# The opening of a fused transformer block is folded into the first pass over the row maxima

### Which function is being tuned?

```python
xn = layernorm(x)
# attention, 16 heads of 8, with ALiBi and a causal mask
q, k, v = xn @ Wq + bq, xn @ Wk + bk, xn @ Wv + bv
s = q @ k.T / sqrt(8) - slope[h] * (t - 1 - arange(t))     # then causal
attn = softmax(s) @ v @ Wo + bo
# mixture of 8 experts of width 512, the best 2 for each token
top_vals, top_idx = top_k(xn @ Wr, 2)
ffn = sum over the 2 of softmax(top_vals) * (silu(xn @ Wg) * (xn @ Wu)) @ Wd / sqrt(12)
out = x + attn + ffn
```

### What was edited?

- Only batches 0 and 1 are projected ahead of the first max pass. Batch 0 goes in halves of 512 tokens, and group 0 is loaded as soon as a half of its parts is stored. The 18 pieces of TensorE work of batches 2 and 3 are put between the chunks of the first max pass; their parts are split by GpSimd in groups 0 to 3 and stored in groups 2 and 4.
- VectorE normalises with a moments instruction (`bn_stats`) and one operation per tile; the squares on ScalarE go. ScalarE takes the logits and values out of PSUM; the bias of v is added where GpSimd copies the values.
- Batch 0's parts of k are stored through GpSimd's own DMA queue. The fixed rows of the stacks are written as 32 full rows and issued by ScalarE behind the first square root.
- The nine padding transfers go to groups 0, 1 and 3, each time behind the second half's maxima. The routing is cut into single VectorE operations, one behind every fourth chunk from group 0 on; its two counting matmuls run in group 2; the scatters start in group 5, straight from the normalised rows, without a staging copy. The expert weights are loaded from group 5 on instead of group 1.
- Some buffers share memory in another way, to make room.

The core of the diff:

```diff
+LATE_PIECES = (0, 1, 4, 5, 6, 8, 9, 12, 13, 16, 17, 20, 21, 22, 24, 25, 28, 29)
...
+COUNT_GROUP, COUNT_AT = 2, 4
+SCATTER_FROM = 5
+SCATTERS_AFTER = {3: 4, 8: 1, UNITS - 1: 1}
+MORE_SCATTERS_TO = SCATTER_FROM + 4
+PADS_IN = {0: range(0, 3), 1: range(3, 6), 3: range(6, 9)}
+assert PAD_LOADS == 9
+LATER_SPLITS = {2: 2, 4: 3}
+WEIGHTS_FROM = 5
...
+            for hf in range(2):
+                sp.wait_ge(s_part3[0], hf + 1)
+                store_split(0, 0, slice(hf * HALF, (hf + 1) * HALF), s_q_first[hf])
+            sp.wait_ge(s_fixed, 4 * 16)
+            for hf in range(2):
+                sp.wait_ge(s_q_first[hf], 5 * 16)
+                sp.wait_ge(s_k_first[hf], PARTS * 16)
+                load(0, hf)
+            for hf in range(2):
+                load(1, hf)
+            def store_later_split(b):
+                for s in range(2):
+                    sp.wait_ge(s_part3[s], 2 + b)
+                    store_split(b, s, slice(0, T), s_split[b])
+            store_later_split(1)
...
+                for i in PADS_IN.get(g, ()):
+                    sp.dma_start(slots[i * PAD * P:(i + 1) * PAD * P, :].rearrange("(j p) c -> p j c", p=P),
+                                 padrow[:, :, :]).then_inc(s_padded, 16)
+                if g in LATER_SPLITS:
+                    store_later_split(LATER_SPLITS[g])
...
+            mine = k_split[0:NHG].rearrange("g h r t -> (g h) r t")
+            for hf in range(2):
+                cols = slice(hf * HALF, (hf + 1) * HALF)
+                pool.wait_ge(s_part3[1], hf + 1)
+                for k in range(PARTS):
+                    nc.gpsimd.dma_start(mine[:, k * HD:(k + 1) * HD, cols], split[0][:, 1, k, cols]
+                                        ).then_inc(s_k_first[hf], 16)
...
+            def scatter(k):
+                r, n = divmod(k, NT)
+                if k == NT:
+                    pool.wait_ge(s_scatter[0], NT * 16)
+                    nc.gpsimd.tensor_copy(xn[:, :, C:ROW], meta[:, :, 1, 0:2]).then_inc(s_second, 1)
+                    pool.wait_ge(s_second, 1)
+                pool.indirect_dma_start(slots[:, :], bass.IndirectOffsetOnAxis(ap=slot_of[:, n, r:r + 1], axis=0),
+                                        xn[:, n, :], None).then_inc(s_scatter[r], 16)
...
-                nc.scalar.activation(sq, xn[:, b * T:(b + 1) * T], ACT.Square).then_inc(s_sq, 1)
...
+            def take_first(hf, s):
+                cols = slice(hf * HALF, (hf + 1) * HALF)
+                act.wait_ge(s_qk_ps, 2 * hf + s + 1)
+                for dst in (full[0][s][:, cols], split[0][:, s, 0, cols]):
+                    nc.scalar.activation(dst, ps[:, banks_of(0, 1 + s)[hf], :], ACT.Identity, bias=affine[s][0],
+                                         scale=affine[s][1]).then_inc(s_qk, 1)
...
+            deviations(0, 0, 1)
+            for par in range(2):
+                for stacks, fixed in ((qs, fixed_q), (ks, fixed_k)):
+                    act.dma_start(stacks[par][ROW_ONE:ROW_ONE + ROWS_FIXED, :, :, :].rearrange("r f h t -> r (f h t)")
+                                  .bitcast(u16), fixed).then_inc(s_fixed, 16)
+            act.wait_ge(s_wqk, 4 * 16)
+            nc.scalar.mul(bias_q_scaled[:, :], bias_qk[:, 0:1], HD ** -0.5).then_inc(s_bias, 1)
+            copy_tokens(0)
+            act.wait_ge(s_bias, 1)
+            for s in range(2):
+                take_first(0, s)
+            deviations(1, 1, 2)
+            for s in range(2):
+                take_first(1, s)
+            copy_logits(0)
+            take_values(0)
+            copy_tokens(1)
+            copy_logits(1)
+            deviations(2, 2, B)
+            for s in range(2):
+                take_later(1, s)
+            take_values(1)
...
+                copy_tokens(b)
+                copy_logits(b)
+                for s in range(2):
+                    take_later(b, s)
+                take_values(b)
+                if b == 2:
+                    negate_maxima(0, 0)
...
-                dve.wait_ge(s_x[b % 2], 16 * (b // 2 + 1))
-                link(nc.vector.tensor_reduce(inv, tiles(xb[b % 2]), AX.X, ALU.add))
-                link(nc.vector.tensor_scalar(t, inv, 1.0 / C, None, ALU.mult))
-                mine = tiles(xn[:, b * T:(b + 1) * T])
-                nc.vector.tensor_tensor(mine, tiles(xb[b % 2]), col(t), ALU.subtract).then_inc(s_xc, 1)
-                dve.wait_ge(s_sq, b + 1)
-                link(nc.vector.tensor_reduce(inv, tiles(sq), AX.X, ALU.add))
-                nc.vector.tensor_scalar(var, inv, 1.0 / C, EPS, ALU.mult, ALU.add).then_inc(s_var, 1)
-                dve.wait_ge(s_var, b + 1)
-                dve.wait_ge(s_std, b + 1)
-                link(nc.vector.reciprocal(r, std))
-                link(nc.vector.tensor_tensor(t, r, r, ALU.mult))
-                link(nc.vector.tensor_tensor(t, t, var, ALU.mult))
-                link(nc.vector.tensor_scalar(t, t, -0.5, 1.5, ALU.mult, ALU.add))
-                link(nc.vector.tensor_tensor(t, t, r, ALU.mult))
-                nc.vector.tensor_tensor(mine, mine, col(t), ALU.mult).then_inc(s_xn, 1)
...
+            def measure(b):
+                for j in range(BT):
+                    if b == 0 and j % QT == 0:
+                        dve.wait_ge(s_x_first[j // QT], 16)
+                    if b and j == 0:
+                        dve.wait_ge(s_x[b], 16)
+                    last = nc.vector.bn_stats(moments[:, b * BT + j, :], xb[b][:, j * C:(j + 1) * C])
+                link(last)
...
+            def normalise(b):
+                for j in range(BT):
+                    n = b * BT + j
+                    last = nc.vector.tensor_scalar(xn[:, n, 0:C], xb[b][:, j * C:(j + 1) * C], mean[:, n:n + 1],
+                                                   r[:, n:n + 1], ALU.subtract, ALU.mult)
+                last.then_inc(s_xn, 1)
...
+            measure(0)
+            variances(0, 0, 1)
+            scales(0, 0, 1)
+            normalise(0)
+            measure(1)
+            variances(1, 1, 2)
+            for s in range(2):
+                split_first(0, s)
+            scales(1, 1, 2)
+            normalise(1)
+            for s in range(2):
+                split_first(1, s)
+            for b in range(2, B):
+                measure(b)
+            variances(2, 2, B)
+            scales(2, 2, B)
+            for b in range(2, B):
+                normalise(b)
...
+                    if i % 4 == 2:
+                        settled()
+                        next(choosing if g < COUNT_GROUP else placing, None)
+                    if (g, i) == (COUNT_GROUP, COUNT_AT):
+                        take_counts()
...
+            def later_pieces():
+                for b in range(2, B):
                     for i in range(2):
-                        last = nc.tensor.matmul(ps[:, 2 + 2 * s + i, :], w[:, :],
-                                                xt[b % 2][:, i * HALF:(i + 1) * HALF], start=True, stop=True)
-                    last.then_inc(s_qk_ps, 1)
-                if b:
-                    pe.wait_ge(s_v, 2 * b)
-                for j in range(BT):
-                    last = nc.tensor.matmul(ps[:, 6 + j // 4, (j % 4) * P:(j % 4 + 1) * P],
-                                            xt[b % 2][:, j * P:(j + 1) * P], wv_sb[:, :], start=True, stop=True)
-                last.then_inc(s_v_ps, 1)
-            pe.wait_ge(s_mask, 1)
-            pe.wait_ge(s_ones, 1)
-            nc.tensor.matmul(ps[:, 0, 0:NT * E], before_sb[:, :], mask_bf[:, :], start=True, stop=True)
-            nc.tensor.matmul(ps[:, 1, 0:NT * E], ones_bf[:, :], mask_bf[:, :], start=True, stop=True
-                             ).then_inc(s_count, 1)
+                        transpose_tokens(b, i)
+                        yield
+                    route(b)
+                    yield
+                    for s in range(2):
+                        for i in range(2):
+                            project(b, s, i)
+                            yield
+                    for i in range(2):
+                        value(b, i)
...
-            pe.wait_ge(s_qk, 4 * B)
-            pe.wait_ge(s_v, 2 * B)
+            pe.wait_ge(s_qk, projected(1, 1))
+            pe.wait_ge(s_v, 4)
+            pieces = later_pieces()
             for i in range(FILLS):
                 chunk(0, i)
+                if i in LATE_PIECES:
+                    next(pieces)
...
-            pe.wait_ge(s_meta, 1)
+            pe.wait_ge(s_qk, projected(B - 1, 1))
+            pe.wait_ge(s_v, 2 * B)
...
```

More of the change, by code:

```diff
@@ L221, in build @@
         wd_sb = weights[:, 2 * E * HID:3 * E * HID]
[L222 to L225, removed]
+        xb = [weights[:, b * T:(b + 1) * T] for b in range(B)]
+        xt = [weights[:, 4 * T:5 * T], attn[:, 0:T]]
+        full = [[weights[:, at:at + T] for at in (5 * T, 6 * T)], xb[0:2]]
         rest = [weights[:, 7 * T:8 * T], weights[:, 8 * T:9 * T]]
@@ L246, in build @@
         bo_row = sb("bo_row", [P, C])
```

(237 more changed lines are left out.)

328 lines of the change are left out of this document (143 added, 185 removed).

### What does the profiler show before the change?

How to read it: one execution, slowest core, us unless ns; L and a number is a source line. 1 busy time by engine, 2 the same in 40 slices (tenths; PEclk the granted TensorE clock), 3 DMA queues, 4 the chain that set the end, 5 groups by cost and what they waited for, 6 DMA issues and landing times.

```text
span 774.6 us, 17771 instructions
## 1 busy us (share of the span) xinstructions
PE 702.5 (91%) x5610; PEld 434.4 (56%) x5611; DVE 591.3 (76%) x1773; ACT 436.6 (56%) x892; POOL 327.7 (42%) x625
## 2 busy tenths in 40 slices
PE   2973599999999999999999999998899999999980
PEld 2552134444444444444444443543699999999980
DVE  5697999888888988988988898882456666666645
ACT  3542037877777776777777777678543333333330
POOL 2354025543653563464456356447123333333330
PEclk9976559999999999999999999999999999999995
DMA  7779932145224324413211211203122222222218
GB/s 158 167 197 273 195 60 58 41 104 114 66 67 108 85 51 105 108 34 102 74 48 44 69 53 41 65 16 121 18 46 50 51 51 45 50 49 50 51 34 325
DMA packets 114493, 66.74 MB, mean 86 GB/s; under 512 B 65804, under 2 KB 102924, under 8 KB 114428
## 3 DMA queue, kind: packets, MB, share of 16 engines
q1 hardware_dynamic: 99596, 50.12, 27.7%
q10 hardware_dynamic: 10512, 6.89, 4.2%
q0 software_dynamic: 4320, 8.92, 3.5%
HBM read 41.30 MB, written 24.19 MB: 85 GB/s over the span
## 4 chain that ended last, share of the span: by engine, by line
PE 74%; DVE 9%; DMA 6%; issue 3%; ACT 3%; POOL 3%; SPq 1%; POOLq 0%; ACTq 0%; DVEq 0%
PE ps L1230 16%; PE ps L1084 15%; PE ps L1131 15%; PE ps L1113 14%; PE ps L1240 8%; PE ps L1142 2%; DMA ks<-alibi_parts 2%; DMA vall<-routed 2%; DMA qs<-mt 1%; DVE mx L926 1%; POOL prob_sb L599 1%; DVE junk L921 1%; ACT prob_sb L700 1%; PE ps L1049 1%; PE ps L1212 1%
## 5 line engine op out<-in xcount | busy, mean ns | idle before, releaser
L700 ACT ACTIVATE prob_sb<-ps 128x512 f32<-128x512 f32 (+1 forms) x608 | 307.4, 577 | 106.8 <-PE ps L1113 81.4
L921 DVE CUSTOM_DVE_ANT_0 junk<-ps,causal_sb 128x256 bf16<-128x256 f32 (+3 forms) x512 | 218.5, 486 | 40.2 <-PE ps L1084 37.4
L1084 PE MATMUL ps<-ks,qs 99*128 99x512 bf16 (+3 forms) x768 | 233.2, 341 | 9.9 <-DVE mx L921 7.6
L1113 PE MATMUL ps<-qs,ks 127*128 127x128 bf16 (+4 forms) x1152 | 226.0, 275 | 3.7 <-DMA qs<-mt 2.2
L926 DVE TENSOR_REDUCE mx<-ps 128x1 f32<-128x512 f32 x256 | 157.2, 681 | 7.0 <-PE ps L1084 5.7
L599 POOL TENSOR_SCALAR_AFFINE_SELECT prob_sb<-prob_sb 128x512 f32<-128x512 f32 x128 | 79.5, 633 | 188.6 <-ACT prob_sb L700 188.6
L1131 PE MATMUL ps<-prob_sb,vs 128*32 128x512 f32 (+3 forms) x1536 | 156.8, 496 | 0.6 <-POOL prob_sb L599 0.3
L1084 PEld LDWEIGHTS ps<-ks,qs 99*128 99x128 bf16 x768 | 70.8, 99 | 125.9 <-DVE mx L921 37.5
L1113 PEld LDWEIGHTS ps<-qs,ks 102*128 102x128 bf16 (+1 forms) x1152 | 101.6, 98 | 69.7 <-ACT prob_sb L700 10.5
L1230 PE MATMUL ps<-row_t,prob_sb 128*128 128x128 f32 x1136 | 138.4, 275 | 1.1 <-DVE row_t L974 1.1
L1230 PEld LDWEIGHTS ps<-row_t,prob_sb 128*128 128x128 f32 x1136 | 132.5, 192 | 1.3 <-issue 1.3
(11 more groups left out here) (133 smaller groups left out, 499.1 us busy)
## 6 DMA issues: line engine op xcount, KB each, us to landing
qs<-q_split SPq DMA_DIRECT2D x96, 96.0 KB
ks<-k_split SPq DMA_DIRECT2D x96, 96.0 KB
slots<-padrow ACTq DMA_DIRECT2D x9, 520.0 KB, 10.7
row_x<-slots SPq DMA_DIRECT2D x144, 32.0 KB
q_split<-weights SPq DMA_DIRECT2D x10, 256.0 KB, 4.8
q_split<-prob_sb SPq DMA_DIRECT2D x10, 256.0 KB, 4.0
weights<-in_L_attn_x SPq DMA_DIRECT2D x4, 512.0 KB, 5.0
weights<-in_L_ffn_Wg SPq DMA_DIRECT2D x8, 256.0 KB, 2.9
```

The source lines that it names most:

```text
L700: nc.scalar.activation(prob[u % PROBS][:, h:h + heads, 0:n], ps[:, score_bank(g, j), 0:heads * n].rearrange("p (c t) -> p c t", c=heads), ...
L921: ins = nc.vector.tensor_tensor_reduce(out=junk[bank][:, k * n:(k + 1) * n], in0=src, in1=causal_sb[:, HALF - n:HALF], scale=1.0, scalar=N ...
L1084: last = nc.tensor.matmul(ps[:, bank_of("chunk", g, i), k * n:(k + 1) * n], qs[g % 2][0:ROW_MAX, qt // QT, h + k, (qt % QT) * P:(qt % QT + ...
L1113: last = nc.tensor.matmul(ps[:, score_bank(g, j), k * n + lo - q0:k * n + hi - q0], ks[g % 2][0:rows, kt // QT, h + k, (kt % QT) * P:(kt % ...
```

### What were the times without the change?

| what | value |
|---|---|
| median of three runs | 776.27 us (775.56 to 778.5) |
| the profiled execution: its time, its span | 776.42 us, 774.6 us |
| TensorE (PE) busy | 702.5 us, 91% of the span |
| VectorE (DVE) busy | 591.3 us, 76% |
| ScalarE (ACT) busy | 436.6 us, 56% |
| GpSimd (POOL) busy | 327.7 us, 42% |
| mean granted TensorE clock, share of full speed | 0.947 |

### What happened to the run time?

Run time went down by 3.4%.

The changed kernel takes 750.97 us (750.08 to 751.68) against 775.91 us of the kernel before in the same comparison: ratio 0.9663, 95% interval 0.9628 to 0.9698, faster by about 25 us. The forecast was 747 us, in a range of 734 to 763. The kernel before was timed again beside the experiments: 776.38 us with the first three, 777.09 us with the last.

What follows compares the result with a forecast made beforehand. The serial opening, 107.5 us before the first score, was to shorten; TensorE bounds the groups behind it, busy 409 of 412.5 us. 776 - 35 (earlier first score) + 6 (returned in the groups) = 747 us, 8 in 10 between 734 and 763.

Steps and rivals of the forecast that it cites:

- The first max pass at 38 us instead of 86.8: Opening: first max pass waits only for batch 0 and batch 1's projections, starting at 38 us, about 49 us sooner.
- the forecast's 72 us: End of the opening: first score of group 0 comes near 72 us, some 35 us earlier.
- A first max pass of 34 us, bound by TensorE: First max pass, group 0: TensorE bounds it instead of VectorE, 34 us instead of 20.7, 13 us given back.
- The forecast's own two terms: First max pass on TensorE: about 24 us for the two batches moved in, about 19 us of chunks at half clock.
- Six us given back in the groups: Groups: routing goes into VectorE's slack; padding, later splits and stores share SyncE's queue with the maxima, charged 6 us.
- The routing's 16 us taken off the path: Opening: routing leaves the path to the first max pass; its 16 us go into about the first six groups.
- The strongest way to end slower: First max pass stalls on ScalarE's half-clock copies, padding delays maxima's transfers in groups 0, 1, 3: about 784 us; slower 0.04.

Runs made afterwards that it cites:

- the first three: Changed kernel with GpSimd's split of batch 1 waiting for all normalising, 749.93 us; with batches 2 and 3 ahead of the first chunk, 763.22; with routing ahead too, 765.20.
- the last: Changed kernel with late batches and routing ahead of the first max pass, and the choice of experts waiting for all batches' values: 773.17 us, ratio 0.9941.

### Why was the prediction right, and where its terms were off?

The main cause of the 25 us is that the first score of group 0 starts at 76.7 us instead of 107.3. Putting the new orders back one on another divides the gain:

| step back from the changed kernel | time, us | step, us | first score, us |
|---|---|---|---|
| the change | 751.0 | | 76.7 |
| late batches ahead of the first max pass | 763.2 | 12.2 | 85.9 |
| and the routing ahead of it | 765.2 | 2.0 | 97.7 |
| and the choice of experts behind the values | 773.2 | 8.0 | 104.8 |
| the kernel before | 775.9 to 777.1 | 3.9 (2.3 to 6.9), timed together | 107.3 |

Half of the gain is TensorE's work on batches 2 and 3, the late ones, beside maxima that VectorE reads anyway: the first score comes 9.2 us earlier by it, and about 2.5 us more come from the first period of the groups, which TensorE then runs at full clock. In this order of steps a third, 7 to 8 us, comes from the choice of experts, the routing's first half, beginning before the values are copied, which ScalarE's taking the logits and values out of PSUM allows: it began at 59.4 us, and at 68.0 us when it had to wait for the values, as it did in the kernel before. What VectorE saves by no longer copying them itself was not tried apart. The remaining 3.9 us, 2.5 of them ahead of the first score, were not taken apart.

The shares hold for this order of steps alone. By the program's order the choice of experts needs the logits of all four batches; with the routing in front, VectorE reads no maximum before the late batches are through, and there is no pass to put them beside. So moving the routing is a condition of the 12.2 us.

- **The first max pass at 38 us instead of 86.8: right for TensorE, 8.4 us early for VectorE.** The 86.8 us is the first maximum that VectorE read; TensorE's first chunk had started at 78.2 us, behind the routing's two counting matmuls. After the change the first chunk started at 37.3 us, but the first maximum came at 46.4 us although its chunk was ready. Not foreseen was that GpSimd split batch 1 while VectorE normalised batches 2 and 3, and sixteen operations that take 4.2 us took 13.8. With GpSimd held back the normalising took 4.2 us and the first score came 3.1 us earlier, at 73.6 us; that is the larger part of the 4.7 us between the forecast's 72 us and the 76.7 measured. The median time did not fall clear of the noise by it: 749.9 us, with half-clock stretches of TensorE in groups 0 and 1 of the profiled execution.
- **A first max pass of 34 us, bound by TensorE: the limit right behind the first maximum, the size near.** It took 30.3 us from the first maximum to the first score, 39.4 us from the first chunk. TensorE was busy 32.1 of those 39.4 us, and from 47 to 77 us 28.4 of 29.6; before that it waited 4.5 us for the first maximum. The forecast's own two terms, 24 us of late work and 19 us of chunks at half clock, add to 43 us; 34 is near what they give with the chunks at full clock, which it did not say. The granted clock was 0.51 up to 47 us and 0.82 behind it.
- **Six us given back in the groups: the size right (5.2 us), by luck, since the reason was wrong.** The prediction held that the routing's 16 us fit into about 18 us of VectorE's slack, and charged the 6 us to padding, splits and stores in SyncE's queue. With late batches in front, taking the routing alone out of the groups and leaving those transfers in them, five periods fell from 147.1 to 138.7 us; in the kernel before, which has neither in its groups, they took 137.1. The routing is what costs: in the changed kernel TensorE waited 4.9 us for VectorE's maxima in 117 us of those groups, without the routing in them not at all, and 0.6 us for the maxima's transfers either way. An average slack of 12% does not mean that each operation finds a gap.
- **The routing's 16 us taken off the path: far less was left of them.** The prediction took them off whole and charged the groups nothing for them. Beside late batches in front, moving it into the groups brings the first score 11.8 us earlier and lengthens the groups by 9.0 us; 2.0 us are left in the measured times. In a kernel whose ScalarE copies the values it costs less in front than it did, since its first half runs beside the last projections and ScalarE's copies of them. With the choice held behind the values, as it was before, this step and that one come to 10.0 us.
- **The strongest way to end slower** was that ScalarE's copies stall the pass at half clock and the padding holds back the maxima, about 784 us. TensorE did run part of the pass at the lower clock (0.51 from 37 to 47 us, 0.82 from 47 to 77 us), but it was idle only 1.2 us in the second of these stretches, and its wait for the maxima's transfers was nothing in group 0 and 0.6 us in groups 1 to 4.

### What carries over to other kernels?

Work in front of a pipelined loop can be put beside the loop's own lead-in where that is bound by another engine; here late projections on TensorE under maxima on VectorE were worth 12 us. Before moving small operations into a loop that looks 12% free on their engine, ask whether the bounding engine waits on that engine step by step: 16 us of routing gave back 9 of the 12 us that it gained. And look whether a serial stretch begins late only because its engine has copies out of PSUM to do first: with the routing in front, beginning the choice of experts without waiting for the values was worth 7 to 8 us.

### What did the runs show of the hardware?

GpSimd's work in SBUF held VectorE up, and not the other way. VectorE's normalising of a 128x128 float32 tile from SBUF to SBUF, with two scalars per partition, took 0.34 us by itself and up to 2.28 us while GpSimd worked on float32 and bfloat16 tiles in SBUF; GpSimd's first subtraction took 2.18 us beside it and 2.12 us without it. VectorE's maxima, read from PSUM with one operand in SBUF, took 0.69 us beside the same GpSimd work, as much as without it (0.68 us). The Trainium skill says in "GPSIMD Engine Reference", section "Key points", that GpSimd shares its SBUF interfaces with VectorE, with contention for VectorE instructions in a 2-port performance mode or with two SBUF inputs. The stretched normalising bears out that there is contention; in which mode it ran no row here shows.

TensorE's clock was a second term in the time of this opening. It was granted at half, 1.2 GHz, from 40 to 52 us of the changed kernel: TensorE had been busy 1.0 us of the 4 before that stretch, 3.5 us of its first 8, and all of its last 4. A second dip, to a mean of 0.59 from 64 to 68 us, came when TensorE had been busy 3.5 of the 4 us before. With the late batches in front the first max pass waited on VectorE, and the stretch from 77 to 107 us had a mean of 0.68 where the changed kernel had 1.00. There the first period of the groups took 30.6 us, in the changed kernel 28.1.
